# Row dot products as scalar_tensor_tensor, and the softmax maximum as the bias of eight exponentials

### What does this kernel compute?

```python
# cross attention: 16 heads of 32, q from the normed x, k and v from the context
energy = jnp.einsum('nqhd,nkhd->nhqk', q, k)          # 8 x 16 x 512 x 77
energy = energy * mask
energy = jnp.where(energy == 0, NEG_FILL, energy)
attention = jax.nn.softmax(energy, axis=-1)
out = jnp.einsum('nhql,nlhd->nqhd', attention, v)
# row dot products
scores = jnp.einsum('bsd,do->bso', h, scorer_w) + scorer_b   # self attention
weights = (x @ router_w)[..., 0] + router_b[0]               # router
rmsnorm = x * jax.lax.rsqrt(jnp.mean(x * x, -1, keepdims=True) + 1e-06) * g   # routed block, twice
```

### Which lines change?

The maximum's addition on GpSimd and its semaphore go. ScalarE takes the negated maximum as a bias instead, which is one number per partition, so it does one exponential per head (8 of 128 x 77) where it did one of 128 x 616. VectorE's maximum waits for the exponentials of two half tiles earlier instead of the addition. And four places that multiply two rows and sum them use scalar_tensor_tensor with accum_out instead of tensor_tensor_reduce: the scorer, the router, and the two sums of squares in the routed block.

```diff
@@ -437,8 +437,8 @@
                 junk, _ = spare(b)
                 dv.wait_ge(h_ready, n * TT + TT)
                 for t in range(TT):
-                    step(nc.vector.tensor_tensor_reduce(junk, xb[:, t, :], sw[:, :], 1.0, 0.0, ALU.mult,
-                                                             ALU.add, score[:, t:t + 1]))
+                    step(nc.vector.scalar_tensor_tensor(junk, xb[:, t, :], 1.0, sw[:, :], ALU.mult, ALU.mult,
+                                                        accum_out=score[:, t:t + 1]))
                 done.wait(dv)
                 nc.vector.tensor_scalar(score[:, :], score[:, :], sbias[:, 0:1], None, ALU.add).then_inc(score_ready, 1)
 
@@ -847,8 +847,8 @@
         wq_turned, wq_copied = sem("wq_turned"), sem("wq_copied")
         stats_ready, scales_ready, scales2_ready, xl_ready, turned, t_copied = (
             sem(n) for n in ("x_stats_ready", "scales_ready", "scales2_ready", "xl_ready", "turned", "t_copied"))
-        e_ready, masked, fill_ready, filled, max_ready, shifted, p_ready = (
-            sem(n) for n in ("e_ready", "masked", "fill_ready", "filled", "x_max_ready", "shifted", "x_p_ready"))
+        e_ready, masked, fill_ready, filled, max_ready, p_ready = (
+            sem(n) for n in ("e_ready", "masked", "fill_ready", "filled", "x_max_ready", "x_p_ready"))
         pt_ready, pt_copied, pv_ready, att_ready, x2_ready = (
             sem(n) for n in ("x_pt_ready", "pt_copied", "x_pv_ready", "att_ready", "x2_ready"))
         stats2_ready, xl2_ready, info_ready, row_ready, row_copied, sel_ready = (
@@ -1018,11 +1018,6 @@
 
                     pl.wait_ge(fill_ready, n.count(HALVES, i + 1))
                     nc.gpsimd.tensor_tensor(e[:, i % 4], e[:, i % 4], fill[:, i % 2], ALU.add).then_inc(filled, 1)
-                if kind == "max":
-                    pl.wait_ge(max_ready, n.count(HALVES, i + 1))
-                    nc.gpsimd.tensor_tensor(e[:, i % 4], e[:, i % 4],
-                                            e_max[:, i % 2].unsqueeze(2).broadcast_to((P, 2 * CH, SK)),
-                                            ALU.add).then_inc(shifted, 1)
                 if kind == "pv_take":
                     pl.wait_ge(att_ready, n.count(HALVES, i + 1))
                     pl.wait_ge(base_out[n.par][i // 2], n.had * 16 + 1)
@@ -1071,8 +1066,11 @@
                     wait(act, e_ready, n.count(HALVES, 2 * i - 2))
                     nc.scalar.copy(xl_t[:, i % 2, :], t_bank[:, :]).then_inc(t_copied, 1)
                 if kind == "max":
-                    act.wait_ge(shifted, n.count(HALVES, i + 1))
-                    nc.scalar.activation(e[:, i % 4], e[:, i % 4], ACT.Exp).then_inc(p_ready, 1)
+                    act.wait_ge(max_ready, n.count(HALVES, i + 1))
+                    for h in range(2 * CH):
+                        ins = nc.scalar.activation(e[:, i % 4, h, :], e[:, i % 4, h, :], ACT.Exp,
+                                                   bias=e_max[:, i % 2, h:h + 1])
+                    ins.then_inc(p_ready, 1)
                 if kind == "t":
                     act.wait_ge(pt_ready, n.count(HALVES, i + 1))
                     wait(act, pv_ready, n.count(HALVES, i - 1))
@@ -1128,7 +1126,7 @@
                                             ALU.mult).then_inc(fill_ready, 1)
                 if kind == "max":
                     dv.wait_ge(filled, n.count(HALVES, i + 1))
-                    wait(dv, shifted, n.count(HALVES, i - 1))
+                    wait(dv, p_ready, n.count(HALVES, i - 1))
                     nc.vector.tensor_reduce(e_max[:, i % 2], e[:, i % 4], AX.X, ALU.max,
                                             negate=True).then_inc(max_ready, 1)
                 if kind == "pv_take":
@@ -1149,8 +1147,8 @@
                     weights = info[:, n.par, :, 0]
                     dv.wait_ge(xl2_ready, n.count(TT, i + 1))
                     done.wait(dv)
-                    done.mark(nc.vector.tensor_tensor_reduce(junk[:, :], xl2[:, n.par, i, :], rw[:, :], 1.0, 0.0,
-                                                             ALU.mult, ALU.add, info[:, n.par, i, 0:1]))
+                    done.mark(nc.vector.scalar_tensor_tensor(junk[:, :], xl2[:, n.par, i, :], 1.0, rw[:, :], ALU.mult,
+                                                             ALU.mult, accum_out=info[:, n.par, i, 0:1]))
                     if i == TT - 1:
                         done.wait(dv)
                         step(nc.vector.tensor_scalar(weights, weights, rb[:, 0:1], None, ALU.add))
@@ -1566,8 +1564,8 @@
                                             ).then_inc(read[kind], 1)
                 if kind == "xs":
                     dv.wait_ge(read["xs"], i + 1)
-                    nc.vector.tensor_tensor_reduce(junk[:, :], xs[:, i, :], xs[:, i, :], 1.0, 0.0, ALU.mult, ALU.add,
-                                                   ss[:, i:i + 1]).then_inc(ss_ready, 1)
+                    nc.vector.scalar_tensor_tensor(junk[:, :], xs[:, i, :], 1.0, xs[:, i, :], ALU.mult, ALU.mult,
+                                                   accum_out=ss[:, i:i + 1]).then_inc(ss_ready, 1)
                     dv.wait_ge(ss_ready, i + 1)
                     if i == NT - 1:
                         dv.wait_ge(sincos_ready, 1)
@@ -1619,8 +1617,8 @@
                     nc.vector.tensor_tensor(x1f[:, i, :], bank((kind, i))[:, :], xs[:, i, :], ALU.add
                                             ).then_inc(read[kind], 1)
                     dv.wait_ge(read[kind], i + 1)
-                    nc.vector.tensor_tensor_reduce(junk[:, :], x1f[:, i, :], x1f[:, i, :], 1.0, 0.0, ALU.mult, ALU.add,
-                                                   ss2[:, i:i + 1]).then_inc(ss2_ready, 1)
+                    nc.vector.scalar_tensor_tensor(junk[:, :], x1f[:, i, :], 1.0, x1f[:, i, :], ALU.mult, ALU.mult,
+                                                   accum_out=ss2[:, i:i + 1]).then_inc(ss2_ready, 1)
                     dv.wait_ge(ss2_ready, i + 1)
                 if kind == "th":
                     nc.vector.tensor_tensor(h2_t[:, :, P * i:P * i + P],
```

### What does the profiler show before the change?

One profiled execution on the slowest core, in us unless ns is written; L12 is line 12 of the kernel. 1 busy time (PEld: TensorE's weight loads), 2 busy tenths in 40 slices (PEclk: granted clock), 3 DMA queues, 4 the chain that ended last, 5 costly groups with the idle time before them and its releaser, 6 DMA issues. The chain is left out here.

```text
span 2319.7 us, 35694 instructions
## 1 busy us (share of the span) xinstructions
PE 2134.8 (92%) x12029; PEld 1665.7 (72%) x12029; DVE 1345.7 (58%) x3145; ACT 844.9 (36%) x1541; POOL 431.3 (19%) x669
## 2 busy tenths in 40 slices
PE   3999999999999999999999999978898989978899
PEld 2886787688588688678768858846787888854543
DVE  5584376278177258437627817735787878745500
ACT  2442343244144144234324414415444444313210
POOL 2100100010010010010001001015676667520000
PEclk9999999999999999999999999998787878769899
DMA  5001000100100100100010010012013112150000
GB/s 190 1 2 33 24 1 16 41 1 5 52 1 1 56 1 1 33 24 1 15 42 1 3 54 1 1 56 62 26 59 130 57 57 66 51 199 1 1 0 18
DMA packets 46136, 80.23 MB, mean 35 GB/s; under 512 B 10067, under 2 KB 10067, under 8 KB 45448
## 3 DMA queue, kind: packets, MB, share of 16 engines
q1 hardware_dynamic: 45320, 75.85, 9.8%
q0 software_dynamic: 640, 2.10, 0.2%
HBM read 60.11 MB, written 17.83 MB: 34 GB/s over the span
## 5 line engine op out<-in xcount | busy, mean ns | idle before, releaser
L403 ACT ACTIVATE probs<-s_bank,nmax 128x512 f32<-128x512 f32 (+3 forms) x512 | 249.4, 525 | 369.1 <-DVE nmax L534 266.8
L686 PE MATMUL o_bank<-vals,probs_t 128*128 128x65 f32 x2560 | 329.1, 272 | 0.1
L686 PEld LDWEIGHTS o_bank<-vals,probs_t 128*128 128x128 f32 x2560 | 312.5, 192 | 13.3 <-DVE probs_t L542 13.0
L534 DVE TENSOR_REDUCE nmax<-s_bank 128x1 f32<-128x512 f32 (+2 forms) x384 | 184.5, 509 | 189.0 <-PE s_bank L663 185.4
L710 PE MATMUL pj_bank<-w_o,o_t 128*128 128x512 f32 x512 | 221.8, 594 | 6.0 <-ACT o_t L411 6.0
L542 DVE COPY probs_t<-pt_bank 128x512 f32<-128x512 f32 x320 | 218.1, 682 | 2.2 <-PE pt_bank L671 2.0
L671 PE MATMUL pt_bank<-ident,probs 128*128 128x128 f32 x1280 | 194.9, 275 | 15.7 <-DVE o_t L449 15.7
L659 PE MATMUL s_bank<-k_twice,q_both 128*128 128x512 f32 (+3 forms) x512 | 190.1, 373 | 2.1 <-DVE k_lo L522 2.1
L317 POOL TENSOR_TENSOR idle<-ones 128x4 f32<-128x4 f32 x41 | 8.2, 200 | 978.2 <-DMA probs<-in_x 976.1
L710 PEld LDWEIGHTS pj_bank<-w_o,o_t 128*128 128x128 f32 x512 | 96.6, 190 | 126.5 <-issue 126.5
L518 DVE SCALAR_TENSOR_TENSOR q_both<-pj_bank,q_both 64x512 fp32r<-64x512 f32 x128 | 88.2, 689 | 141.8 <-ACT q_both L390 139.2
(11 more groups left out here) (268 smaller groups left out, 4223.0 us busy)
## 6 DMA issues: line engine op xcount, KB each, us to landing
xb<-in_x SPq DMA_DIRECT2D x9, 1024.0 KB, 5.6
xt<-x SPq DMA_DIRECT2D x36, 256.0 KB, 2.8
probs<-in_x SPq DMA_DIRECT2D x32, 256.0 KB, 2.6
x<-probs SPq DMA_DIRECT2D x32, 256.0 KB, 2.0
am<-in_L_ffn_attention_mask SPq DMA_DIRECT2D x8, 1024.0 KB, 5.3
out<-x SPq DMA_DIRECT2D x32, 256.0 KB, 2.1
w_sb<-in_L_ffn_w SPq DMA_DIRECT2D x2, 4096.0 KB, 20.4
o_t<-in_L_attn_w_v SPq DMA_DIRECT2D x2, 1024.0 KB, 9.9
```

What stands on the lines that cost most here:

```text
L403: ins = nc.scalar.activation(probs[:, i % 2, c0:c0 + nk], s_bank[i % 2][:, c0:c0 + nk], ACT.Exp, bias=nmax[:, i % 4, n:n + 1])
L534: ins = nc.vector.tensor_reduce(nmax[:, i % 4, n:n + 1], s_bank[i % 2][:, c0:c0 + nk], AX.X, ALU.max, negate=True)
L686: ins = nc.tensor.matmul(o_bank[slot][:, o0:o0 + VW], probs_t[:, i % 2, c0 + P * kt:c0 + P * kt + P], vals[:, kt, 2 * p + h, :], start=(kt ...
```

### How fast was the old version?

| | |
|---|---|
| time, median of 3 | 2310.07 us (2309.79 to 2315.15) |
| the profiled execution | 2321.41 us, span 2319.7 us |
| TensorE busy | 2134.8 us (92%) |
| VectorE busy | 1345.7 us (58%) |
| ScalarE busy | 844.9 us (36%) |
| GpSimd busy | 431.3 us (19%) |

### Did it help?

Run time stayed within half a per cent, down by 0.4%.

The changed kernel takes 2302.45 us (median of 7 runs, 2296.5 to 2308.54) against 2310.39 us for the kernel before (7 runs, 2308.72 to 2316.91): ratio 0.996, 95% interval 0.9943 to 0.9977. The profiled executions are 2303.6 us and, before, 2321.41 us, which is 11 us above that kernel's median; so the traces are compared by what happens in them, and the times by the runs.

A forecast was written before the change was run, and what follows sets the result against it. VectorE was taken as the bound where norms, dot products and ranks fall, TensorE in the other slots; of about 20 us VectorE saving, 10 to 13 reach the end: 2310 - 11 = 2299 us, range 2284 to 2314.

The forecast's parts named there:

- VectorE's relief: Cross attention: without GpSimd's 64 additions, about 0.3 us less per half tile, 20 us of VectorE, 10 to 13 reaching the end.
- The chain from maximum to probabilities: Cross attention: 1.22 + 0.72 us and a wait in GpSimd's queue before; stays about as long with eight exponentials.
- The cost of the eight exponentials: Cross attention: 1.4 to 1.9 us more ScalarE per half tile; a couple of us may be lost; slower overall 0.18.
- The mean load of ScalarE over the stage: Cross attention: 90 to 120 us more ScalarE work, from 198.53 of 480 us busy to about 63%.
- The new form of the dot product: Scalar_tensor_tensor costs about what the custom reduction does, 737 against 669 ns at the least; no weight in the first stage.

### Why was the forecast right, and where its steps were not?

The forecast was 2299 us, 2284 to 2314, faster with a chance of 0.60. The time, 2302.45 us, lies in the range, and the change is faster: 0.996 of before, 0.9943 to 0.9977. Its reasons hold in part only.

**The main cause.** The kernel is faster mainly because ScalarE no longer waits for GpSimd between maximum and exponential; of the gains this is the largest. With GpSimd's addition kept as work on spare tiles that nobody waits for, and one exponential of full width as before (the maximum not subtracted), the kernel took 2296.69 us, 0.9928 of before (0.9915 to 0.9941). That kernel has VectorE as slow beside GpSimd as before (residual row 1058 ns in the mean, 1083 before) and ScalarE as lightly loaded. The same work with the wait in place, only the form of the dot products changed, took 0.9983 of before (0.9967 to 0.9998). So the wait alone is worth about 0.55%, 12.7 us (8 to 17 by the two intervals), and the eight exponentials take most of that back (below).

ScalarE works its list in order. In a step where it stood 2.73 us for GpSimd, the copy of the context keys that lay behind came 2.52 us after the step's start, 0.24 us with the wait gone and the addition idle, and TensorE had waited for it. From the kernel with only the form of the dot products changed to the one with the wait gone, TensorE's wait for those copies fell from 5.3 to 1.2 us and for the exponentials from 7.8 to 0.8 us, while its wait for VectorE's masking rose from 24.1 to 31.6 us. A step is the time from the masking of one half tile to the next: the step from half tile 5 to 6 of a sequence fell from 6.10 to 5.19 us in the mean of the six later sequences, 5.5 us together. The first two sequences fell from 77.99 to 73.42 us, which is about as far as single executions lie apart.

In the changed kernel itself the same gain isn't seen at that step, which takes 6.47 us. The copy comes 1.71 us after the masking, but TensorE doesn't wait for it: in the six later sequences it waited 3.4 us for key copies and 3.5 us for exponentials where the wait was in place, and 0 and 1.5 us in the changed kernel. No run has VectorE relieved and the wait kept, so what each is worth is shown in one order only, the wait taken away first.

**VectorE's relief: the mechanism right, its worth in time too high.** The forecast was 0.3 us less on each of 64 instructions, 20 us in all, half to two thirds of it in the time. VectorE gained 23 us: the dot product went from 1108 to 695 ns in the mean, the residual row from 1083 to 867, the fill flags from 534 to 486. But with an idle addition put back on GpSimd the changed kernel took 0.9971 of before (0.9955 to 0.9987) instead of 0.996, and with one exponential 0.9928 instead of 0.99: 2.5 and 6.5 us, both with overlapping intervals, where 10 to 13 were forecast. Most is given back three steps later. In the six later sequences the step from half tile 2 to 3, where the residual rows lie, is 5.37 us instead of 6.32, and the step from 5 to 6, where VectorE waits for TensorE, 6.47 instead of 5.21. From half tile 2 to 6 the kernel with the idle addition is even a little shorter, 23.03 against 23.40 us. What remains lies where the ranks and half of the dot products do: from half tile 6 of a sequence to half tile 2 of the next it is 30.57 us against 31.77.

The Trainium skill, page "SBUF — State Buffer", section "SBUF: two separate sides", says that VectorE with two SBUF inputs and GpSimd hold a shared pair of ports exclusively, one blocking the other for the whole instruction. The traces agree for the most part: the dot product measured 692 ns without the addition and 1108 in the mean beside it, and 1757 ns, 1.09 more than its least of 669, where it began together with an addition of 1.21 us. The addition, 1.22 us at the median, took about 1.66 where a dot product or a residual row was already running when it began.

**The chain from maximum to probabilities: the length right, the gain left out.** It was said to stay about as long, by 1.22 + 0.72 us and a wait against 2.1 to 2.6 for the eight. The eight took 2.11 us, and from the end of the maximum to the end of the last exponential it was 3.43 us in the mean before and 3.90 in the changed kernel. The step that failed is that the same length was taken for the same time: what stands in ScalarE's order behind the wait was put at nothing as a gain, and only a couple of us of loss were named for it. With the idle addition and the eight exponentials the chain was 3.36 us in the mean of the six later sequences, 3.49 with the wait in place, and still these sequences took 317.10 us instead of 322.81.

**The cost of the eight exponentials: mis-sized.** A couple of us were forecast. With one exponential instead, the changed kernel took 2292.53 us, 0.99 of before (0.9879 to 0.992), where the kernel with eight (and the old form of the dot product, whose effect there lies within the intervals) took 0.9952 in the same session: about 12 us. Beside the idle addition it is 0.9971 against 0.9928, 9.9 us. All of it lies in the first two sequences, 83.65 against 71.45 us; in the other six it is 313.21 against 313.90. With one exponential in the first 14 half tiles only, the kernel took 2287.83 us, 0.9885 of before (0.9869 to 0.99). In the first sequence, which has 9.5 of the 12.2 us, no ranks or dot products fill VectorE yet and a step with one exponential is 2.3 to 5.9 us. TensorE waited up to 1.85 us for the eight; behind that wait the granted clock fell from 1.00 to 0.50. In the first eight half tiles it is 0.84 in the mean instead of 0.99, and the same 179 or 180 matmuls took 38.9 us instead of 29.4. The mean load of ScalarE over the stage, 60% where 63% were forecast, hides this.

The Trainium skill, page "VectorE: DVE Perf Modes", section "The TRN2 errata — SBUF-src ops pay a fixed extra latency per instruction", gives ScalarE 224 cycles and one per element at 1.2 GHz; an estimate from that page is 251 ns for 77 columns and 700 ns for 616. The traces agree: the eight begin 251 ns after one another in the mean, and the one took 717 ns.

**The new form of the dot product** costs what the old one does, as forecast, where GpSimd's addition is gone: 693 ns at the median and 692 in the mean. The changed kernel with the old form took 2303.19 us, 0.9952 of before against 0.996. Beside the addition the new form is shorter, 995 ns against 1108 in the mean, and alone it gave 3.9 us (0.9983), where nothing was forecast.

So it was luck that the sum came out near the truth, from terms that were off in both directions. By the ratios, in us of 2310: the form of the dot products beside GpSimd -3.9, the wait -12.7, VectorE's contention -6.5, the eight exponentials +13.9, together -9.2. With the eight exponentials in from the start, the same runs give -3.9 for the form, -2.8 for the wait taken away and the eight put in, and -2.5 for the contention. The split between the small terms is no surer than the intervals allow.

### What carries over to other kernels?

Ask of an instruction that waits on a slow engine what stands behind it in its own in-order queue; that gave time here, although the chain itself was no shorter in the changed kernel. Work out an added load by stretch, the filling of the pipeline included: an engine that is 60% busy over the stage cost about 12 us in its first two sequences. And time saved on an engine that alternates with another as the bound can be given back where the other is the bound.

### What was not expected of the hardware?

Eight exponentials in a row are shown at 351 ns each but take 2.11 us together, as they begin 251 ns after one another: single durations of short instructions overlap, and their sum, 2.81 us, overstates the load. An instruction of VectorE with only one tensor input also took longer beside GpSimd: the fill flags, 480 ns at the least, took up to 1302 ns before, right behind the start of an addition of the maximum, and at most 844 ns after. And one wait of TensorE of 1.85 us at the start of the stage was followed by a fall of the granted clock from 1.00 to 0.50, with the matmuls right behind it at 2.15 us instead of 1.20.
